# Values of two key steps multiplied back to back, every second step, in a fused attention layer

### What is the reference?

```python
# batch (16, 1024, 256); HEADS = 16, hd = 16
qkv = sn_dense(batch, W_qkv, u_qkv, sigma_qkv)
q, k, v = split_heads of qkv
att = einsum('bhqd,bhkd->bhqk', q, k) * hd ** -0.5
att = where(causal == 0, big_neg, att)
att = softmax(att, axis=-1)
x = einsum('bhqk,bhkd->bhqd', att, v)
attn = sn_dense(x, W_proj, u_proj, sigma_proj)
x = layernorm(batch + attn)
x_dq = clip(x / input_scale, -448, 448).astype(float8_e4m3fn) * input_scale
x = layernorm(x + x_dq @ (weight_fp8 * weight_scale).T + bias)
```

### What does the change do?

The values of steps s-3 and s-2 are now issued one right after the other in the middle of every odd step s, where before the values of step s-2 were issued in the middle of every step. The running cost that lays the maxima, and the cost by which projection and finish work is woven in, no longer count the values. The copies of the transposed fp8 activations (`f_qt_copy`) are laid earlier within their slot.

```diff
@@ group_events @@
-    steps_cost = sum(8 * step_columns(s)[1] / 2400 + 0.4 + BETWEEN for s in range(NS))
+    steps_cost = sum(4 * step_columns(s)[1] / 2400 + 0.2 + BETWEEN for s in range(NS))
@@ group_events, in the loop over the steps @@
             if h == 1:
                 out.append(Event("gap", u, 0))
-                if s >= LAG or not first:
-                    behind = (s - LAG) % NS
-                    du = 0 if s >= LAG else -1
-                    cost = 4 * step_columns(behind)[1] / 2400 + 0.2
-                    out.append(Event("values", u + du, behind, 0, cost))
-                    for c in range(2):
-                        if behind == LAST[c]:
-                            out.append(Event("evacuate", u + du, c))
-                steps_spent += 4 * cols / 2400 + 0.2
+                if s % 2 and (s > LAG or not first):
+                    for lag in (LAG + 1, LAG):
+                        behind = (s - lag) % NS
+                        du = 0 if s >= lag else -1
+                        out.append(Event("values", u + du, behind))
+                        for c in range(2):
+                            if behind == LAST[c]:
+                                out.append(Event("evacuate", u + du, c))
@@ weave @@
-            items.append(((k + r / len(slot)) / len(slots) * base_cost, e))
+            late = 0.3 if e.kind == "f_qt_copy" else 1.0
+            items.append(((k + late * r / len(slot)) / len(slots) * base_cost, e))
```

### Where does the old version spend its time?

How to read it: one execution, slowest core, us unless ns; L and a number is a source line. 1 busy time by engine, 2 the same in 40 slices (tenths; PEclk the granted TensorE clock), 3 DMA queues, 4 the chain that set the end, 5 groups by cost and what they waited for, 6 DMA issues and landing times.

```text
span 2565.8 us, 50342 instructions
## 1 busy us (share of the span) xinstructions
PE 2385.4 (93%) x15892; PEld 1124.3 (44%) x15892; DVE 1973.0 (77%) x6695; ACT 1812.0 (71%) x4228; POOL 1148.0 (45%) x1938
## 2 busy tenths in 40 slices
PE   4599999999999999999999999999999999998983
PEld 3344444444444444444444444444444444433332
DVE  2477778888888888888888888887888888887842
ACT  3176677777777777777777777777777777767662
POOL 1123344444455444444544444455444445534353
PEclk8799999999999999999999999999999999999996
DMA  2555454546555554555455456545554555444311
GB/s 88 128 116 121 114 123 103 126 108 149 119 127 122 117 116 113 140 129 126 115 129 117 110 128 134 126 122 129 119 104 125 130 133 117 111 101 87 80 48 38
DMA packets 219225, 294.20 MB, mean 115 GB/s; under 512 B 64720, under 2 KB 165328, under 8 KB 206672
## 3 DMA queue, kind: packets, MB, share of 16 engines
q1 hardware_dynamic: 218960, 290.98, 49.8%
HBM read 186.52 MB, written 84.93 MB: 106 GB/s over the span
## 4 chain that ended last, share of the span: by engine, by line
PE 67%; DVE 9%; ACT 9%; DMA 4%; issue 4%; POOL 3%; SPq 1%; ACTq 0%; DVEq 0%; POOLq 0%
PE a_pv L861 17%; PE a_s L842 17%; PE a_bank L874 15%; PE a_bank L892 7%; PE a_bank L897 4%; ACT a_probs L946 4%; PE a_bank L906 4%; PE a_bank L924 3%; DVE p_left L1049 3%; DMA a_sums<-a_out_t 2%; DVE a_masked L1019 2%; DVE a_row_part L1024 2%; ACT p_parts L957 2%; ACT f_y L990 1%; PE a_bank L883 1%
## 5 line engine op out<-in xcount | busy, mean ns | idle before, releaser
L946 ACT ACTIVATE a_probs<-a_s 128x512 f32<-128x512 f32 (+3 forms) x3072 | 1387.6, 493 | 425.7 <-PE a_s L842 404.6
L1019 DVE CUSTOM_DVE_ANT_0 a_masked<-a_bank,w_causal 128x128 f32<-128x128 f32 (+3 forms) x2048 | 908.8, 484 | 155.5 <-PE a_bank L874 153.5
L842 PE MATMUL a_s<-a_q,a_k 99*128 99x512 bf16 (+3 forms) x3072 | 987.4, 332 | 33.0 <-ACT a_probs L946 25.1
L874 PE MATMUL a_bank<-a_k,a_q 96*128 96x512 bf16 (+3 forms) x3072 | 828.2, 329 | 46.0 <-DMA a_q<-scratch_qk 20.8
L1024 DVE TENSOR_REDUCE a_row_part<-a_bank 128x1 f32<-128x512 f32 x1024 | 666.1, 681 | 121.9 <-PE a_bank L874 118.6
L861 PE MATMUL a_pv<-a_probs,a_v 128*32 128x512 f32 (+3 forms) x6144 | 659.5, 501 | 7.4 <-POOL a_probs L1116 7.1
L1116 POOL TENSOR_SCALAR_AFFINE_SELECT a_probs<-a_probs 128x512 f32<-128x512 f32 x512 | 327.7, 640 | 750.2 <-ACT a_probs L946 749.3
L842 PEld LDWEIGHTS a_s<-a_q,a_k 99*128 99x128 bf16 x3072 | 288.7, 97 | 689.3 <-ACT a_probs L946 495.3
L874 PEld LDWEIGHTS a_bank<-a_k,a_q 96*128 96x128 bf16 x3072 | 289.8, 99 | 262.6 <-issue 28.1
L892 PE MATMUL a_bank<-p_xt,w_qk 128*128 128x256 f32 x1024 | 275.4, 394 | 32.2 <-DVE p_left L1049 18.1
L1148 POOL TENSOR_TENSOR p_parts<-p_left,p_parts 128x256 bf16<-128x256 f32 x256 | 176.8, 691 | 258.1 <-ACT p_parts L961 258.1
(11 more groups left out here) (87 smaller groups left out, 1677.2 us busy)
## 6 DMA issues: line engine op xcount, KB each, us to landing
scratch_qk<-p_parts SPq DMA_DIRECT2D x96, 512.0 KB, 4.1
a_inv_wide<-scratch_inv SPq DMA_DIRECT2D x512, 64.0 KB, 2.1
a_k<-scratch_qk SPq DMA_DIRECT2D x64, 384.0 KB, 5.6
a_q<-scratch_qk SPq DMA_DIRECT2D x64, 384.0 KB, 7.1
p_xt<-batch_transposed SPq DMA_DIRECT2D x32, 512.0 KB, 6.0
scratch_v<-p_v SPq DMA_DIRECT2D x32, 512.0 KB, 3.5
a_k<-scratch_qk SPq DMA_DIRECT2D x64, 256.0 KB, 7.7
a_q<-scratch_qk SPq DMA_DIRECT2D x64, 256.0 KB, 8.2
```

What stands on the lines that cost most here:

```text
L842: nc.tensor.matmul(s_ps[(HG * s + h) % S_BANKS][:, 0:cols], k_stack[buf][0:STACK, h, kt * P:(kt + 1) * P], q_stack[buf][0:STACK, h, first: ...
L874: last = nc.tensor.matmul(into[:, i * n:(i + 1) * n], q_stack[buf][0:ROWS, h0 + i, qt * P:(qt + 1) * P], k_stack[buf][0:ROWS, h0 + i, k0:k ...
L946: nc.scalar.activation(probs[s % PROBS][:, h, 0:cols], s_ps[(HG * s + h) % S_BANKS][:, 0:cols], ACT.Exp, scale=SCALE).then_inc(exp_done, 1)
L1019: last = nc.vector.tensor_tensor_reduce(out=masked[job.bank][:, i * cols:(i + 1) * cols], in0=from_bank[:, i * cols:(i + 1) * cols], in1=W ...
```

### How fast was the old version?

| | before |
|---|---|
| median time | 2564.51 us |
| profiled execution | 2567.55 us, span 2565.8 us |
| TensorE (PE) busy | 2385.4 us, 93% |
| VectorE (DVE) busy | 1973.0 us, 77% |
| ScalarE (ACT) busy | 1812.0 us, 71% |
| GpSimd (POOL) busy | 1148.0 us, 45% |
| chain that ended last | PE 67%, DVE 9%, ACT 9%, DMA 4%, issue 4%, POOL 3% |
| of it by line | values L861 17%, scores L842 17%, maxima L874 15% |

### What did the forecast say?

TensorE was taken to bound the kernel, busy 491.58 of 500 us in the middle. From 2564.5 us, 77 us of saved switching less 15 us of new waits gave 2502 us, range 2470 to 2542.

### What happened to the run time?

Slower: a run takes 4.0% more time than it did.

The changed kernel takes 2667.72 us (median of 4 runs, 2660.21 to 2670.99) against 2563.69 us for the kernel before; the ratio is 1.0399, with a 95% interval of 1.0378 to 1.0419. The forecast was 2502 us.

A forecast was written before the change was run, and what follows sets the result against it.

The forecast's parts named there:

- The cost of a visit to the values: TensorE, switching between full-width work and 32-column parts: 0.24 us a change, 768 visits become 384, 77 us saved (58 to 92).
- The new waits: TensorE at score and maxima banks: 0.03 to 0.05 us a pair, about 15 us lost in all.
- the rival: ScalarE's silences behind pairs don't come back, three score banks: 154 us lost, about 2640 us; chance of slower 0.08.
- The clock: TensorE in the middle of the run: granted clock taken as 1.00, with no loss charged for it.

### Why was the prediction wrong?

The main cause: the change saves TensorE 85 us of switching and brings it 184 us elsewhere, nearly all of them new waits for banks that VectorE and ScalarE have not yet freed. Pairing the values alone took 2610.94 us, and the new laying alone (of maxima and woven work, with the values in every step) 2606.66 us, against 2564.25 us beside them; both together took 2667.72 us. (Left-over time, here and below, is TensorE's time from the start of one matmul record to the start of the next, less what its columns need at 2.4 GHz. The 85 us are the part around and in the values, the 184 us the part everywhere else.)

- **The cost of a visit to the values: right.** The forecast read 0.24 us a visit off the starts of the matmuls and took 77 us for 384 visits less. The trace after shows 1.86 us where two visits had taken 2.00 us, 0.09 us more saved ahead of them, and 85 us in all. The Trainium skill, TensorEngine Tiling (Array Packing), section Key Properties, says: "Changing tiling mode (not just tile) drains the TensorE". The trace agrees: the cost is paid once per switch, whether one or two values stand behind it.
- **The new waits: mis-sized, and this step failed.** The forecast charged 15 us, because ScalarE had 120 and VectorE 88 of 500 us to spare and "should mostly catch up". Measured are 132 us of new left-over time for the pairing alone and 184 us with the new laying. Spare time summed over 500 us says nothing of the one to three microseconds in which a bank must be free. Pairing put its new left-over time into the steps without values: it rose from 1.10 to 3.46 us a group in the even steps and fell in the odd ones from 1.32 to 0.94. The likely reading is that in the kernel before, where TensorE was idle only 8 of 500 us, the other engines finished their work behind the visit to the values, and without it TensorE comes by too early. That reading fits the place of every new wait, but no kernel put other work into the empty steps to test it.
- **The laying of the maxima: left out of the sum, and this step failed too.** The forecast put no price on it. With the old laying of the maxima put back into the changed kernel it took 2606.06 us, so the new laying costs 62 us there. It puts two or three maxima behind the first score of most steps, where one or two stood before. A bank with a projection in it is then asked for again while ScalarE and VectorE still have it: TensorE's wait for VectorE's remainder of the projection went from 7.5 us to 65.2 us with the new laying alone.
- **The mechanism of the rival: mostly wrong, its time near by luck.** The strongest way to the other side was named with 154 us of waits and 2640 us, by silences of ScalarE behind a pair that the three score banks can't bridge. But TensorE's waits for the score banks were 55.9 us with the pairing alone, against 25.1 us before. With a score put between the two values, so that TensorE is away no longer than before, these waits stayed at 58.8 us, the kernel took 2660.18 us and kept 82 of the 132 us of new left-over time. So at most some 50 us of it hang on the long hold. With half of the exponentials left out, the pairing cost 8 us and not 47: ScalarE's load is a part of what TensorE waits for. But 99 us of new left-over time stay with ScalarE 23% lighter, and of the waits with a name more are at the banks of maxima and projections than at the score banks.
- **The clock: a small loss not foreseen.** Between 200 and 2200 us the records show 55 us at 1.2 GHz after the change, and 7 us before. At half speed that is at most 24 of the 103 us, and it is part of the left-over times above and not beside them. It follows the waits: the pairing alone had 24 us at the lower level and the laying alone 10 us. The prediction took 2.4 GHz throughout, from a stretch of the kernel before in which the granted clock was 1.00.

What stays open is how the 62 us of the laying divide between VectorE's bursts and the order in which the four banks are asked for. Moving the one reciprocal that waits for a DMA out of the way took VectorE's wait there from 132.7 to 11.1 us and the time only from 2668 to 2654 us, so that wait is 13 us of it at most. Open too is how much of the pairing's loss is VectorE's: no kernel made its maxima lighter.

### What carries over to other kernels?

In this kernel TensorE was 98% busy in the middle, ScalarE 76% and VectorE 82%, and yet the two had no slack to give at the places where TensorE met them. Before joining two pieces of TensorE's work, ask for each chain (bank filled, copied, freed) what stood between its ends, and whether it still fits when that piece is gone. Here a saving of 0.23 us in every second step was lost to waits in the other steps. Change the placement, and the cost by which the rest is laid, in separate builds: here the two by themselves lost 1.9% and 1.7%, which the kernel with both could not show.

### What did the runs show of the hardware?

- A change between full-width work and the four 32-column parts costs 0.24 us: 0.09 us ahead of the first part and 0.15 us within and behind the last. Going from one step's values straight to the next costs nothing: 1.86 us for two of 512 columns, against 2 x 0.85 us of columns and 0.15 us.
- TensorE's granted clock fell to 1.2 GHz in the middle of the run although TensorE was idle there only 7% of the time and in no wait longer than 2.2 us: 55 us at the lower level between 200 and 2200 us, in 15 stretches, against 7 us with 2% idle in the kernel before, in two stretches that begin within 1.3 us of the end of waits of 3.82 and 2.37 us. Eleven of the 15 after the change begin within 1.3 us of the end of a wait of 1.32 us, the wait that ended at 1122.94 in front of a maxima bank among them. TensorE is busy throughout the stretch behind it, at a granted clock of 0.50 (windows view):

```profile
1124.20:1127.40 3.20, 3.20 (x14) 0.96 (x16) 2.08 (x7) 1.89 (x7) 0.64 (x1) 0.50 0.05 11
```

- One DMA that moves the sums landed 9.59 us after its issue. SyncE had issued seven loads of the next group in the 4.1 us before it (chain view of the kernel after). That these loads held it up is likely and was not tested:

```profile
1397.60 0.59 SPq L574
...
1401.22 0.42 SPq L583
...
1401.74 9.59 DMA a_sums<-a_out_t
```
